# Block projection of an eight-core language-model tower: keys and values as separate steps, values of the last two tiles last, both rotation products on GpSimd

## The diff under test

The step `kv` becomes `keys` and `values`. The keys of tiles 2 and 3 and the turn of tile 3 are taken up ahead of the second slot's queries or of its norm, the values of tiles 2 and 3 go behind the second slot's rotations, and the last keys' transposes stay the last step. GpSimd makes the cosine product as well (a 128x256 product behind its two 128x128 ones), into one of two buffers, and VectorE is left with the sum.

```diff
@@ -998,8 +998,8 @@
         MEAN, RSTD, FACTOR, OF_QUERIES, OF_KEYS = range(5)
 
         q_raw = m.sb("q_raw", [P, NQ])
-        rc, rs = m.sb("rc", [P, HKV, RD]), [m.sb(f"rs{i}", [P, HKV, RD]) for i in range(2)]
-        m.sb("under_ahead", [P, 2840])
+        rc, rs = ([m.sb(f"{x}{i}", [P, HKV, RD]) for i in range(2)] for x in ("rc", "rs"))
+        m.sb("under_ahead", [P, 2584])
         norm_q = m.sb("norm_q", [P, NQ])
         in_order = [m.bank(f"bank{i}") for i in range(8)]
         X_bank = [in_order[0], in_order[2]]
@@ -1018,20 +1018,19 @@
         OF_TILE = lambda j: SLOTS + j
         by_heads = lambda what, s, chunks=range(QUERIES): [(what, s, c) for c in chunks]
         steps = [("deal", 0, 0), ("mean", 0, 0), ("norm", OF_TILE(1), 0), ("own", 0, 0), ("norm", 0, 0), ("factors", 0, 0),
-                 ("kv", 0, 0), ("x", OF_TILE(1), 0), ("send", 0, 0), ("x", 0, 0), ("mean", 1, 0), ("own", 1, 0), ("norm", 1, 0),
-                 ("kv", 1, 0), ("x", 1, 0), ("factors", 1, 0), ("norm", OF_TILE(2), 0), ("k_rope", 0, 0),
+                 ("keys", 0, 0), ("values", 0, 0), ("x", OF_TILE(1), 0), ("send", 0, 0), ("x", 0, 0), ("mean", 1, 0), ("own", 1, 0), ("norm", 1, 0),
+                 ("keys", 1, 0), ("values", 1, 0), ("x", 1, 0), ("factors", 1, 0), ("norm", OF_TILE(2), 0), ("k_rope", 0, 0),
                  *by_heads("queries", 0, (0, 1)), ("k", 0, 0), ("k_rope", 1, 0), ("queries", 0, 2), ("norm", OF_TILE(3), 0), ("queries", 0, 3), ("k", 1, 0),
-                 ("q_norm", 0, 0), *by_heads("q_rope", 0), ("x", OF_TILE(2), 0),
-                 *by_heads("queries", 1, (0, 1)), ("q", 0, 0), ("queries", 1, 2), ("q", 0, 1), ("q", 0, 2), ("queries", 1, 3), ("q", 0, 3),
-                 ("x", OF_TILE(3), 0), ("q_norm", 1, 0), *by_heads("q_rope", 1),
-                 ("kv", 2, 0), *by_heads("q", 1, (0, 1)), ("k_rope", 2, 0),
-                 ("kv", 3, 0), ("q", 1, 2), ("k", 2, 0), ("q", 1, 3), ("k_rope", 3, 0), ("k", 3, 0)]
+                 ("x", OF_TILE(2), 0), ("q_norm", 0, 0), ("keys", 2, 0), *by_heads("q_rope", 0), ("x", OF_TILE(3), 0),
+                 *by_heads("queries", 1, (0, 1)), ("q", 0, 0), ("k_rope", 2, 0), ("queries", 1, 2), ("q", 0, 1), ("q", 0, 2), ("queries", 1, 3), ("q", 0, 3), ("k", 2, 0),
+                 ("keys", 3, 0), ("q_norm", 1, 0), *by_heads("q_rope", 1), ("k_rope", 3, 0),
+                 ("values", 2, 0), *by_heads("q", 1, (0, 1)), ("values", 3, 0), ("q", 1, 2), ("q", 1, 3), ("k", 3, 0)]
         norms = [n for what, n, _ in steps if what == "norm"]
         turns = [OF_TILE(0), *(n for what, n, _ in steps if what == "x")]
         x_uses = [u for u in steps if u[0] in ("x", "q", "k")]
         ropes = [u for u in steps if u[0] in ("q_rope", "k_rope")]
 
-        uses = [(what, n, c) for what, n, i in steps for c in {"queries": (i,), "kv": range(2)}.get(what, ())]
+        uses = [u for u in steps if u[0] in ("queries", "keys", "values")]
 
         def x_done_at(what, n, i):
 
@@ -1088,6 +1087,8 @@
                     sn = sin[:, place_of(what, n), bass.ts(half, RD // 2)].unsqueeze(1).to_broadcast([P, HKV, RD // 2])
                     mm = pool.tensor_tensor(o[:, :, half], x[:, :, 1 - half], sn, ALU.mult)
                 mm.then_inc(turned, 1)
+                cs = cos[:, place_of(what, n)].unsqueeze(1).to_broadcast([P, HKV, RD])
+                pool.tensor_tensor(rc[r % 2][:], heads(turned_rows(what, n, i)), cs, ALU.mult).then_inc(cosed, 1)
 
         @block.tensor
         def _(pe):
@@ -1107,7 +1108,7 @@
                     pe.wait_ge(added, 1)
                 if u >= BANKS:
                     before, k, d = uses[u - BANKS]
-                    pe.wait_ge(*((q_left, QUERIES * k + d + 1) if before == "queries" else ((k_left, v_lo)[d], k + 1)))
+                    pe.wait_ge(*{"queries": (q_left, QUERIES * k + d + 1), "keys": (k_left, k + 1), "values": (v_lo, k + 1)}[before])
                 return banks[u % BANKS]
 
             def projection(to, n, c):
@@ -1136,10 +1137,11 @@
                 if what == "queries":
                     wait_for_turned(pe, n)
                     projection(bank(what, n, i), n, blk.QUERIES[i]).then_inc(q_done, 1)
-                if what == "kv":
+                if what == "keys":
                     wait_for_turned(pe, OF_TILE(n))
-                    projection(bank(what, n, 0), OF_TILE(n), blk.KEYS).then_inc(k_done, 1)
-                    projection(bank(what, n, 1), OF_TILE(n), blk.VALUES).then_inc(v_done, 1)
+                    projection(bank(what, n, i), OF_TILE(n), blk.KEYS).then_inc(k_done, 1)
+                if what == "values":
+                    projection(bank(what, n, i), OF_TILE(n), blk.VALUES).then_inc(v_done, 1)
                 if what in ("q", "k"):
                     pe.wait_ge(roped, ropes.index((what + "_rope", n, i)) + 1)
                     to = x_bank(what, n, i)
@@ -1196,8 +1198,9 @@
                     act.activation(klog[:, one], ssk[:, one], ACT.Ln, bias=eps[:, 1:2], scale=few[:, SLOTS + n, OF_KEYS:OF_KEYS + 1]).then_inc(k_log, 1)
                     act.wait_ge(k_log, n + 1)
                     act.activation(kroot[:, one], klog[:, one], ACT.Exp, scale=-0.5).then_inc(k_root, 1)
+                if what == "values":
                     act.wait_ge(v_done, n + 1)
-                    act.activation(own.V_h[:, n], bank_of(what, n, 1)[:], ACT.Copy, scale=few[:, SLOTS + n, FACTOR:FACTOR + 1]).then_inc(v_hi, 1)
+                    act.activation(own.V_h[:, n], bank_of(what, n, i)[:], ACT.Copy, scale=few[:, SLOTS + n, FACTOR:FACTOR + 1]).then_inc(v_hi, 1)
                 if what == "queries":
                     act.wait_ge(q_done, QUERIES * n + i + 1)
                     squares(bank_of(what, n, i)[:], ssq[:, n, i:i + 1], q_sum, QUERIES * n + i + 1)
@@ -1289,8 +1292,9 @@
                         dve.wait_ge(x_done, x_done_at("k", n - 2, 0))
                     dve.scalar_tensor_tensor(out=k_raw[n % 2][:], in0=bank_of(what, n, 0)[:], scalar=kinv[:, one], in1=norm_k, op0=ALU.mult, op1=ALU.mult)\
                        .then_inc(k_left, 1)
+                if what == "values":
                     dve.wait_ge(v_hi, n + 1)
-                    dve.scalar_tensor_tensor(out=own.V_l[:, n], in0=bank_of(what, n, 1)[:], scalar=few[:, SLOTS + n, FACTOR:FACTOR + 1], in1=own.V_h[:, n].bitcast(F32),
+                    dve.scalar_tensor_tensor(out=own.V_l[:, n], in0=bank_of(what, n, i)[:], scalar=few[:, SLOTS + n, FACTOR:FACTOR + 1], in1=own.V_h[:, n].bitcast(F32),
                                              op0=ALU.mult, op1=ALU.subtract).then_inc(v_lo, 1)
                 if what == "q_norm":
                     if n == 0:
@@ -1308,13 +1312,9 @@
                 if what in ("q_rope", "k_rope"):
                     r = ropes.index((what, n, i))
                     x = heads(turned_rows(what, n, i))
-                    cs = cos[:, place_of(what, n)].unsqueeze(1).to_broadcast([P, HKV, RD])
-                    dve.wait_ge(*((q_left, QUERIES * n + i + 1) if what == "q_rope" else (k_left, n + 1)))
-                    dve.wait_ge(roped, r)
-                    dve.tensor_tensor(rc[:], x, cs, ALU.mult).then_inc(cosed, 1)
                     dve.wait_ge(cosed, r + 1)
                     dve.wait_ge(turned, r + 1)
-                    dve.tensor_tensor(x, rc[:], rs[r % 2][:], ALU.add).then_inc(roped, 1)
+                    dve.tensor_tensor(x, rc[r % 2][:], rs[r % 2][:], ALU.add).then_inc(roped, 1)
 
 
 class SlotMasks:
```

## The program it belongs to

```python
h = rmsnorm(x, ln1_w)
q = h @ wq            # 512 -> 16 heads x 128
k = h @ wk            # 512 ->  4 heads x 128
v = h @ wv            # 512 ->  4 heads x 128
q = rmsnorm(q, qnorm_w)
k = rmsnorm(k, knorm_w)
def rope(t):          # the first 64 columns of each head
    rot, pas = (t[..., :RD], t[..., RD:])
    rot = rot * cos + rotate_half(rot) * sin
    return jnp.concatenate([rot, pas], axis=-1)
q, k = (rope(q), rope(k))
```

## Baseline

| | before |
|---|---|
| time, median of 3 runs | 462.87 us (462.1 to 487.97) |
| profiled execution: its own time | 459.93 us |
| profiled execution: span of the page's core | 457.9 us |
| spans of the cores | 452.0 to 458.1 us |
| granted TensorE clock, by core | 0.943 to 0.954 of full |
| PE busy (matmul) | 382.0 us, 83% |
| DVE busy | 279.4 us, 61% |
| ACT busy | 233.8 us, 51% |
| POOL busy | 163.9 us, 36% |
| projection stage, first matmul to first matmul of the attention behind | 218.5 to 283.07 us |

### Profiler output for the unedited kernel

The page is one execution under the profiler, slowest core; times in us unless marked ns, Lnnn a source line. Parts: engine busy times, 40 slices in busy tenths (PEclk is TensorE's granted clock), DMA queues, the critical chain, the costliest instruction groups (busy, mean ns, idle before and its releaser), DMA issues. The chain is left out here.

```text
span 457.9 us, 7401 instructions; the slowest of 8 cores (452.0 to 458.1 us)
## 1 busy us (share of the span) xinstructions
PE 382.0 (83%) x2496; PEld 323.0 (71%) x2496; DVE 279.4 (61%) x670; ACT 233.8 (51%) x557; POOL 163.9 (36%) x130
## 2 busy tenths in 40 slices
PE   0799999885758698889899985877999959989995
PEld 0788888773547486667677774766788859879993
DVE  1565656645555768978684777796765446942433
ACT  1376776412637576776343343886654434444510
POOL 0265764101133334432210331334432101698740
PEclk9999999997959898999999999799999978999998
DMA  7910000004920003000120000891000059744001
GB/s 209 279 35 1 1 1 0 1 0 144 305 104 1 1 12 71 0 3 1 36 92 2 1 1 0 220 272 42 1 0 2 0 143 292 256 140 137 1 0 46
DMA packets 24773, 32.71 MB, mean 71 GB/s; under 512 B 4640, under 2 KB 15008, under 8 KB 24608
## 3 DMA queue, kind: packets, MB, share of 16 engines
q1 hardware_dynamic: 24208, 31.71, 23.0%
q10 hardware_dynamic: 528, 0.52, 0.6%
HBM read 31.71 MB, written 0.52 MB: 70 GB/s over the span
## 5 line engine op out<-in xcount | busy, mean ns | idle before, releaser
L785 DVE CUSTOM_DVE_ANT_0 at_Pr<-at_S_bank,all_mask 128x128 f32<-128x128 f32 (+3 forms) x64 | 30.7, 487 | 26.9 <-PE at_S_bank L627 26.9
L1417 POOL TENSOR_SCALAR ba_Pr<-ba_Pr,ba_rden 128x256 f32<-128x256 f32 (+1 forms) x32 | 25.3, 791 | 53.0 <-DVE ba_rden L1522 53.0
L959 POOL TENSOR_TENSOR bw_W_l<-bw_W_in,bw_W_h 128x1024 fp32r<-128x1024 f32 x12 | 28.5, 2374 | 42.2 <-DVE bw_W_h L955 42.2
L730 ACT ACTIVATE at_Pr<-at_Pr,at_least 128x128 f32<-128x128 f32 (+3 forms) x64 | 36.0, 563 | 9.0 <-DVE at_least L785 8.6
L170 POOL TENSOR_TENSOR tok_E_l<-all_H,tok_E_h 128x512 fp32r<-128x512 f32 x16 | 20.8, 1304 | 44.0 <-ACT tok_E_h L300 22.9
L1474 ACT ACTIVATE ba_Pr<-ba_Pr,ba_least 128x256 f32<-128x256 f32 (+1 forms) x32 | 19.7, 616 | 24.5 <-DVE ba_least L1512 24.3
L1609 POOL TENSOR_TENSOR ew_W_l<-ew_W_in,ew_W_h 128x2048 fp32r<-128x2048 f32 x6 | 27.7, 4614 | 8.6 <-ACT ew_W_h L1599 8.6
L633 PE MATMUL at_T_bank<-all_ident,at_Pr 128*128 128x128 f32 x160 | 29.2, 283 | 0.9 <-DVE at_PT L791 0.6
L1614 POOL TENSOR_TENSOR ew_Wd_l<-ew_Wd_in,ew_Wd_h 128x1024 fp32r<-128x1024 f32 x7 | 17.4, 2491 | 29.2 <-ACT ew_Wd_h L1604 29.2
L627 PE MATMUL at_S_bank<-at_K_s,at_Q_s 128*128 128x128 f32 (+3 forms) x64 | 24.6, 396 | 1.7 <-DVE at_least L785 1.6
L1512 DVE CUSTOM_DVE_ANT_0 ba_Pr<-ba_S_bank,sm_mask 128x256 f32<-128x256 f32 (+1 forms) x32 | 17.7, 553 | 11.1 <-PE ba_S_bank L75 10.9
(11 more groups left out here) (287 smaller groups left out, 1371.4 us busy)
## 6 DMA issues: line engine op xcount, KB each, us to landing
bw_W_in<-in_blk_w SPq DMA_DIRECT2D x6, 1024.0 KB, 14.7
bw_W_in<-in_blk_wo SPq DMA_DIRECT2D x8, 512.0 KB, 10.7
ew_W_in<-in_wg SPq DMA_DIRECT2D x8, 512.0 KB, 7.9
ew_W_in<-in_wu SPq DMA_DIRECT2D x8, 512.0 KB, 8.8
ew_Wd_in<-in_wd SPq DMA_DIRECT2D x8, 512.0 KB, 9.8
tok_W_in<-in_tok_w SPq DMA_DIRECT2D x1, 1536.0 KB, 15.3
aw_W_in<-in_attn_w SPq DMA_DIRECT2D x1, 1280.0 KB, 13.9
all_H<-in_pos SPq DMA_DIRECT2D x4, 256.0 KB, 8.4
```

What stands on the lines that cost most here:

```text
L730: act.activation(Pr[s % NP][:, 0:n], Pr[s % NP][:, 0:n], ACT.Exp, bias=least[:, one], scale=-1.0, accum_out=den[:, j % 2, h:h + 1])\
L785: dve.tensor_tensor_reduce(out=Pr[s % NP][:, 0:n], in0=S_bank[s % 2][:, 0:n], in1=mask[:, SEQ - n:SEQ], scale=-SCALE, scalar=-MASKED, op0= ...
L959: pool.tensor_tensor(self.piece(self.W_l, i), self.piece(self.W_in, i), self.piece(self.W_h, i).bitcast(F32), ALU.subtract).then_inc(self. ...
L1417: pool.tensor_scalar(Pr[w % NP][:, 0:n], Pr[w % NP][:, 0:n], rden[:, one], 1.0, ALU.mult, ALU.mult).then_inc(p_norm, 1)
```

## A guess before measuring

TensorE bounds the projection stage until its last projection, then norm, rotation, transpose and copy-out; an early gain of about 3.9 us is lost and about 3 us more paid, giving 465.5 us (461.0 to 469.0 in 8 of 10 cases).

## Measured

The kernel now needs 1.1% more time.

The changed kernel took 466.61 us (median of 6 runs, 464.31 to 495.2) against 462.49 us (459.65 to 487.97) of the kernel before, run beside it. The ratio is 1.0108, with a 95% interval of 1.0077 to 1.0139: about 5.0 us slower (0.0108 x 462.49), between 3.6 and 6.4. The two medians are of all runs and lie only 4.1 us apart; the ratio leaves out the three slow runs (487.97 and 476.25 us before, 495.2 us after). The profiled execution took 468.07 us.

What follows compares the result with a forecast made beforehand.

Steps and rivals of the forecast that it cites:

- The wait behind the turn: At tile 2's keys, directly behind their own turn: TensorE waits for two copies, 0.58 and 0.68 us, with the queue about 1.5.
- The late norm: Second slot's norm, behind the last keys on ScalarE and VectorE: starts about 2 us after their projection ends.
- The earlier last keys: Projection stage's end: a value projection runs behind the rotations, so last keys are roped earlier, taking back most of 3.9 us.
- The rotations on GpSimd: Rotations: sine products 1.1 us plus cosine product about 0.7, so about 1.8 us each where steps took 1.1.
- the early gain of about 3.9 us: TensorE's idle 2.19 us before the last keys' transposes and 1.67 us before the next stage, mostly taken back.
- the new waits: TensorE waits about 1.5 us at tile 2's keys and some 5 us before the first queries' transposes.
- the end of the sum: Behind the last rotation, at about 283 us: sum, transposes and two copies add about 3 us; next stage at about 286.
- The lower clock: Last value projection, behind TensorE's wait of some 5 us: may run at the lower clock; no size given.
- The gain the new order can give: Stage's end: the new order could take back most of 3.9 us of TensorE idle time, waits of 2.19 and 1.67 us.

## Review

### Why the kernel came out about 1% slower, and where the prediction missed

**The main cause.** The kernel went from 462.49 to 466.61 us, a ratio of 1.0108 (1.0077 to 1.0139), because the new list of steps lengthens the end of the projection stage and puts two steps where they eat up what it should win. The stage grew from 64.1–64.6 to 68.4 us, by 4.1 us. The two steps are these. The norm of the second slot (the core's second tile of queries) stands behind the keys of the last tile, so ScalarE and VectorE, which work through the list in order, leave the finished query sums lying until the last keys' projection and its root are done. And the keys of tile 2 are projected directly behind the transposes of tile 2, so TensorE waits 1.7 us for the copies of these. With only the norm moved ahead of the last keys the stage took 65.5–65.6 us; with only the transposes of tile 2 moved ahead of a query projection, 66.5–66.6; with both moved, 63.6–63.8, and the kernel was level with the one before (ratio 0.9990, 0.9963 to 1.0017).

The longer end is read from the traces; no run took it away. With the values last, VectorE's copies for them and for four groups of queries stand between the last keys' rotation and the last keys' transposes: 3.96 us from one to the other, where it was 0.48 before, and no less than 3.95 in any kernel of the new order. So the new order can win only if the last keys are rotated at least 3 us earlier than before. They were rotated 0.9 us later (62.2 us into the stage against 61.3), and 4.3 us earlier (57.0) with both steps moved.

**The direction and size.** The prediction was 465.5 us, slower by about 3 us, with the next stage reached 3 us later. The stage grew by 4.1 us and the kernel, by the ratio, by 5.0 (3.6 to 6.4). The direction was right and the size near.

**The wait behind the turn** was foreseen as about 1.5 us from two copies of 0.58 and 0.68 us and the queue. It measured 1.70 us, and moving these transposes forward gave 1.9 us back at the end of the stage.

**The late norm** was foreseen as well: the scaled copies of the second slot were put some 4 us behind the end of the last keys' projection. In the trace they start at 274.89 us, 3.3 us behind the start of these keys' square sum (271.56). The wait of TensorE for the first rotated queries, put at some 5 us, was 3.78. That the late norm is the dearer of the two misplaced steps was not said; moving it alone took 2.9 us off.

**The earlier last keys.** "The last keys are roped earlier than before" was the gain that the prediction counted on. They were not: with the norm late and the rotations slower the sum of their rotation came 62.2 us into the stage, 0.9 us later than the 61.3 of before. The prediction's own placing, 64.5 us into the stage for the end of the last rotation's products, is later as well.

**The rotations on GpSimd** were priced at 1.8 us each against 1.1 before, with the cosine product at about 0.7 us. The trace has 1.67 us (five in 8.35 us without a gap) and 0.73 us. The price was near, but the weight given to it was the first thing wrong: "the early gain of about 3.9 us is lost to the slower rotation chain and the new waits" counts the rotations as a main term. On the chip the cosine product's place is worth 0.4 us in the changed order (68.0 us with the product back on VectorE), 0.6 us in the old order (64.9 us with only the product moved), and 0.8 us once both steps stand well. A chain that looks unbroken on one engine need not set the price: with VectorE's product back, the last rotation ended 1.0 us earlier, and VectorE then idled 0.93 us for the last values.

**The step that failed** was the end of the sum: "the sum, the transposes and the two copies add about 3 us" behind the last rotation. It measured 6.3 us, from 284.07, when GpSimd finished, to 290.35. The forecast followed the last keys' own data only. VectorE, in the order of its list, also had six copies of low parts to make there: those of two value tiles and of four groups of queries, 4.05 us of work (0.74, 1.28, 0.74 and 1.29 us), queued behind the rotations. The last keys' transposes had to wait for the fifth of them, until 288.06; these keys' own steps from there took 2.3 us. The copies for tile 2's values and the first two groups of queries had their data by 281.5 us; the last values' high part was there only at 286.19. The total still fell near the forecast by luck, because an error on the other side hid 2.4 of these 3.3 us: GpSimd's last product was placed 64.5 us into the stage (283 less 218.5) and ended 62.1 us into it (284.07 less 221.94), as the last keys' projection ended 0.9 us earlier, the first scaled query copy came 0.8 us sooner behind it and the five rotations took 0.7 us less than forecast.

**The lower clock** was named as a possibility for the last value projection. It came: behind the wait of 3.78 us the granted clock read 0.50 from 280 to 284 us, and matmuls of 512 columns started every 0.43 us instead of every 0.23. With the norm moved forward the wait was 1.39 us and the clock stayed at 1.00 there; it was 0.50 only from 284 us on, behind the next long wait, of 3.16 us. The slower value projection did not lengthen the stage: from the last rotation's sum to the last keys' transposes it was 3.96 us with it and 3.95 with that projection at the full clock.

The Trainium skill, page "TensorE: Matmul & The Clock Gate", section "What's actually happening", has these two levels, 1.2 and 2.4 GHz, and ties them to how busy the array has lately been. The traces agree, with 0.50 behind the long wait and 1.00 behind the short one.

**The gain the new order can give** was put at most of 3.9 us, the two waits at the end of the stage. The wait at the stage's boundary (1.67 us) is in every trace whatever the order, so none of these changes could win it. With both steps moved and the cosine product on VectorE the stage took 62.7–63.1 us, 1.4 us less than before, and the kernel's ratio was 0.9967 (0.9942 to 0.9992).

What stays open: the stage explains 4.1 of the 5.0 us. The rest lies within the interval of the measurement (3.6 to 6.4 us), and its source was not sought. That the six copies behind the last rotation could be taken between the rotations, and what this would give, was not tried.

### What to carry to other kernels

When engines walk one shared list, moving a step for TensorE moves it for every engine. Check for each other engine what finished work now stands behind a wait: here a norm whose data was ready stood behind a projection and cost 2.9 us, though TensorE's own order is the same with it moved. After the last product of a chain, count everything that is queued on the engine that must finish it, and not only that chain's own steps. To judge a change of a few microseconds in a long kernel, time the stage on all cores: in one execution of the changed kernel it was the same within 0.1 us where the spans of the cores differed by 10.7, and over all kernels here its spread was at most 1.0 us.

### What the runs showed of the hardware

GpSimd and VectorE took longer when both worked in SBUF. In the changed kernel a pair of GpSimd's 128x128 products took 0.86 us beside VectorE's scaled copies out of PSUM, and 1.05 us when VectorE's sum of two 128x256 tiles ran beside it; that sum took 0.66 to 0.68 us in the five cases where it started 0.07 us behind the pair, and 0.42 with GpSimd idle. In one more case the sum started 0.3 us behind the pair, and only the pair was slow (1.06 us, the sum 0.43). One of the five:

```profile
278.93 1.04 POOL L1088 TENSOR_TENSOR bp_rs<-bp_q_raw,aw_W_in 128x128 f32<-128x128 f32 x2
279.00 0.66 DVE L1317 TENSOR_TENSOR bp_q_raw<-bp_rc,bp_rs 128x256 f32<-128x256 f32 x1 [1.03 <-POOL bp_rc L1091]
```

The Trainium skill, page "GPSIMD Engine Reference", section "8. Key points", says that GpSimd shares its SBUF interfaces with VectorE and contends with VectorE instructions that have two SBUF inputs; the trace agrees, at about 0.2 us for each side where the two started together.
